# Gathered rows of a mixture-of-experts layer: fp16 halves turned by DMA instead of fp32 rows turned by TensorE

**Trace summary.** How to read it: one execution, slowest core, us unless ns; L and a number is a source line. 1 busy time by engine, 2 the same in 40 slices (tenths; PEclk the granted TensorE clock), 3 DMA queues, 4 the chain that set the end, 5 groups by cost and what they waited for, 6 DMA issues and landing times.

```text
span 550.6 us, 13032 instructions
## 1 busy us (share of the span) xinstructions
PE 529.0 (96%) x4164; PEld 343.7 (62%) x4164; DVE 400.0 (73%) x892; ACT 307.4 (56%) x592; POOL 248.3 (45%) x242
## 2 busy tenths in 40 slices
PE   5998999999899999999899999999999999999897
PEld 2667787565556565666566666666666656556454
DVE  0387788967887776576888888888888845587666
ACT  3546677762245654544577777777777753233231
POOL 3001133144157787773444344434443105777771
PEclk9999999999999999999999999999999999999999
DMA  8996766659006210101233333333334312555452
GB/s 209 328 382 237 242 202 206 211 164 329 3 17 195 58 41 0 40 2 47 91 116 108 103 101 115 106 100 106 108 108 98 77 58 69 181 159 158 144 162 87
DMA packets 53436, 72.55 MB, mean 132 GB/s; under 512 B 8048, under 2 KB 43440, under 8 KB 53376
## 3 DMA queue, kind: packets, MB, share of 16 engines
q1 hardware_dynamic: 44048, 51.23, 28.7%
q0 software_dynamic: 8608, 17.91, 12.1%
q10 hardware_dynamic: 720, 2.62, 1.3%
HBM read 49.64 MB, written 22.09 MB: 130 GB/s over the span
## 4 chain that ended last, share of the span: by engine, by line
PE 79%; DVE 7%; DMA 5%; issue 3%; POOL 3%; ACT 3%; SPq 0%; DVEq 0%; ACTq 0%; POOLq 0%
PE bank L1478 22%; PE bank L1574 17%; PE bank L1499 12%; PE bank L1600 9%; PE bank L1584 4%; DMA ROWS<-yrow,posi 3%; PE bank L1558 3%; PE bank L1312 3%; POOL ROWS L583 2%; PE bank L1373 2%; PE bank L1339 2%; DVE st L847 1%; PE bank L1353 1%; PE bank L1361 1%; DVE X L1089 1%
## 5 line engine op out<-in xcount | busy, mean ns | idle before, releaser
L1478 PE MATMUL bank<-XTC,WS 128*128 128x512 f16 x768 | 176.4, 379 | 1.6 <-DMA XTC<-xtd 1.1
L1478 PEld LDWEIGHTS bank<-XTC,WS 128*128 128x128 f16 x768 | 74.7, 98 | 80.6 <-DVE WS L925 1.3
L566 POOL DMA_INDIRECT ROWS<-xrow,idx x72 | 77.7, 1080 | 101.8 <-PE bank L1558 88.9
L1574 PE MATMUL bank<-WR,XTB 128*64 x432 | 100.1, 381 | 0.5 <-DVE STAGE L1221 0.5
L1574 PE MATMUL bank<-STAGE,XTB 128*64 128x512 f16 x432 | 100.1, 381 | 0.0
L549 POOL DMA_INDIRECT slot_token<-tokid,sloti x64 | 72.2, 1129 | 34.9 <-issue 19.2
L793 ACT ACTIVATE STAGE<-WR 128x1024 f16 x72 | 76.8, 1066 | 17.9 <-PE bank L1600 17.6
L583 POOL DMA_INDIRECT ROWS<-yrow,posi x64 | 62.8, 981 | 48.1 <-DMA yrow<-ROWS 28.9
L715 ACT ACTIVATE SIL<-bank 128x512 f32<-128x512 f32 x63 | 37.6, 596 | 73.0 <-PE bank L1478 71.8
L1574 PEld LDWEIGHTS bank<-WR,XTB 128*64 128x64 f16 x432 | 44.7, 110 | 43.5 <-issue 7.1
L1499 PE MATMUL bank<-WS,GS 128*128 128x256 f16 x516 | 63.4, 273 | 0.7 <-DVE X L1089 0.7
(11 more groups left out here) (171 smaller groups left out, 844.6 us busy)
## 6 DMA issues: line engine op xcount, KB each, us to landing
WR<-in_routed_w SPq DMA_DIRECT2D x39, 256.0 KB, 4.6
yrow<-ROWS SPq DMA_DIRECT2D x72, 128.0 KB, 1.7
X<-in_x SPq DMA_DIRECT2D x4, 1024.0 KB, 13.4
xrow<-STAGE SPq DMA_DIRECT2D x8, 512.0 KB, 4.8
xtd<-STAGE SPq DMA_DIRECT2D x8, 512.0 KB, 3.0
out<-X SPq DMA_DIRECT2D x7, 512.0 KB, 3.4
WR<-in_shared_w SPq DMA_DIRECT2D x3, 1024.0 KB, 14.2
XTC<-xtd ACTq DMA_DIRECT2D x5, 512.0 KB, 3.3
```

Source lines behind the costliest of these rows:

```text
L566: pool.indirect_dma_start(out=XG[:, u, :], out_offset=None, in_=xrow, in_offset=bass.IndirectOffsetOnAxis(ap=idx[:, b:b + 1].bitcast(U32), ...
L1478: last = pe.matmul(acc[:, :], WS[:, wx, at:at + P], XTC[:, u, xx, k, :], start=(k == 0 and m == 0), stop=(k == KD - 1 and m == 2))
L1574: last = pe.matmul(bank[u][part, :], XTB[:, b % 4, xx, k, part], w[s], start=(k == 0 and m == 0), stop=(k == KD - 1 and m == 2), tile_posi ...
```

**Old kernel.**

| what | before |
|---|---|
| median of three runs | 552.53 us |
| the profiled execution | 552.41 us, span 550.6 us |
| granted TensorE clock | 0.994 |
| TensorE busy | 529.0 us (96%), 4164 matmuls |
| VectorE busy | 400.0 us (73%) |
| ScalarE busy | 307.4 us (56%) |
| GpSimd busy | 248.3 us (45%) |
| chain that ended last | TensorE 79%, VectorE 7%, DMA 5% |
| of it the block transposes, line 1558 | 3% |
| DMA | 72.55 MB, mean 132 GB/s |

**Task.**

```python
x = x + tanh(g_xattn[0]) * xattn(layernorm(x), ctx_768, ...)
h = layernorm(x)
shared_out = (silu(h @ shared_w1) * (h @ shared_w2)) @ shared_w3        # 256 -> 1024 -> 256
scores = sigmoid(h @ router_w)                                          # 16 experts
_, top_idx = top_k(scores + expert_bias, 2)
gates = one_hot(top_idx) summed, times the scores
routed = sum over experts e of gates[:, e] * (silu(h @ w1[e]) * (h @ w2[e])) @ w3[e]   # 256 -> 256 -> 256
x = x + tanh(g_ffn[0]) * (shared_out + routed)
```

**Change tried.**

`xrow` now holds each token's two fp16 halves side by side (1 KB a row, as before). SyncE fills it during the shared steps: for each chunk four DMA transposes of 128 x 512 fp16 turn the stored halves of `xtd` back into rows (`XR`, over `ROWS`), and a store puts them out. In the blocks a gathered block is turned by one DMA transpose from `XG` to `XTB`, on SyncE; the transposes of TensorE and the cuts of ScalarE and VectorE for these rows are gone. ScalarE issues the stores of `yrow`.

```diff
-    xrow = nc.dram_tensor("xrow", (TOK, D), F32, kind="Internal").ap()
+    xrow = nc.dram_tensor("xrow", (TOK, 2 * D), F16, kind="Internal").ap()
...
-        XG = ROWS[:, 0:4, :]
+        XG = ROWS[:, 0:4, :].rearrange("p t d -> p (t d)").bitcast(F16).rearrange("p (t n) -> p t n", t=4)
+        XR = ROWS[:, :, :].rearrange("p t d -> p (t d)").bitcast(F16).rearrange("p (u t n) -> p u t n", u=2, t=TPC)
...
             def store_chunk(c):
-                sp.wait_ge(xl2, c + 1)
-                sp.dma_start(xrow_tiles[:, ds(c * TPC, TPC), :], XL2).then_inc(st_rows, 16)
                 sp.wait_ge(hl2, c + 1)
...
-            sp.wait_ge(routed_ok, 1)
-            for m in range(LATE, E - 1):
-                load_raw(m)
+            def turn_chunk(c):
+                if c >= 2:
+                    sp.wait_ge(st_rows, (c - 1) * 16)
+                for m in range(2 * KD):
+                    sp.dma_start_transpose(XR[:, c % 2, :, m * P:(m + 1) * P],
+                                           xtd[c * P:(c + 1) * P, m * CW:(m + 1) * CW]).then_inc(xr_in[c % 2], 16)
+            def store_rows(c):
+                sp.wait_ge(xr_in[c % 2], (c // 2 + 1) * (2 * KD * 16))
+                sp.dma_start(xrow_tiles[:, c * TPC:(c + 1) * TPC, :], XR[:, c % 2, :, :]).then_inc(st_rows, 16)
+            sp.wait_ge(v_mm, 4)
+            turn_chunk(0)
+            for c in range(NC):
+                if c + 1 < NC:
+                    turn_chunk(c + 1)
+                store_rows(c)
+                if c == NC // 2:
+                    sp.wait_ge(routed_ok, 1)
+                    for m in range(LATE, E - 1):
+                        load_raw(m)
             sp.wait_ge(w_lo, 2 * EARLY + 2)
             load_raw(E - 1)
-            def store_block(i, u):
...
+            def turn_block(b):
+                u = b % 4
+                sp.wait_ge(xg[u], 16 * (b // 4 + 1))
+                if b >= 4:
+                    sp.wait_ge(b_h, b - 3)
+                sp.dma_start_transpose(XTB[:, u, :, :, :].rearrange("p a k n -> p (a k) n"), XG[:, u, :])\
+                    .then_inc(xt_in[u], 16)
...
             def fetch(b):                                  # GpSimd
                 if b >= 4:
-                    pool.wait_ge(b_tx, b - 3)
+                    pool.wait_ge(xt_in[u], b // 4 * 16)
...
+            def store_block(b):                            # ScalarE, for b - 2 and b - 1 behind the g_hi of b + 1
+                u = b % 4
+                act.wait_ge(b_yev, b + 1)
+                act.dma_start(yrow[b * P:(b + 1) * P, :], YS[:, u, :]).then_inc(st_y[u], 16)
...
-            def block_transpose(b):                        # TensorE
...
             def block_hidden(b, e):
-                pe.wait_ge(b_xlo, b + 1)
+                pe.wait_ge(xt_in[b % 4], 16 * (b // 4 + 1))
```

More of the change, by code:

```diff
@@ L219, in flamingo_block @@
         SHARED_ROWS = (bank[3], bank[4])
-        XB = (bank[2], bank[5])
         GB = (bank[3], bank[6])
@@ L287, in flamingo_block @@
         lt_out = sem("lt_out")
+        xr_in = [sem(f"xr_in{i}") for i in range(2)]
         st_rows = sem("st_rows")
@@ L319, in flamingo_block @@
         xg = [sem(f"xg{i}") for i in range(4)]
-        b_tx = sem("b_tx")
-        b_xhi = sem("b_xhi")
-        b_xlo = sem("b_xlo")
+        xt_in = [sem(f"xt_in{i}") for i in range(4)]
         b_h = sem("b_h")
@@ L451, in _ @@
                                      xtd[u * P:(u + 1) * P, :]).then_inc(ld_xtc[u], 16)
-            sp.wait_ge(st_rows, NC * 16)
             sp.wait_ge(st_xt, NC * 16)
@@ L458, in _ @@
                 load_raw(m)
-            sp.wait_ge(routed_ok, 1)
-            for m in range(LATE, E - 1):
-                load_raw(m)
+            def turn_chunk(c):
[17 more added lines that the diff above has]
+                        load_raw(m)
             sp.wait_ge(w_lo, 2 * EARLY + 2)
             load_raw(E - 1)
-            def store_block(i, u):
[L466 to L473, removed]
+            def turn_block(b):
[5 more added lines that the diff above has]
+                    .then_inc(xt_in[u], 16)
+            for b in range(NRUN):
+                turn_block(b)
             sp.wait_ge(s_h, (NC - 2) * J)
@@ L571, in _ @@
                 fetch(b)
-            pool.wait_ge(b_tx, NRUN)
             for u in range(4):
+                pool.wait_ge(xt_in[u], blocks_in_slot(u) * 16)
                 pool.wait_ge(st_y[u], blocks_in_slot(u) * 16)
@@ L767, in _ @@
                                   xtd[(c + 2) * P:(c + 3) * P, :]).then_inc(ld_xtc[c % 2], 16)
[L769 to L774, removed]
             def r_silu(b, u, first=False):
@@ L795, in _ @@
             act.wait_ge(s_g, NSE)
-            x_hi(0)
-            x_hi(1)
             act.wait_ge(routed_ok, 1)
             act.wait_ge(w_lo, 2 * E)
+            w = act.value_load(blk_word[0:1, ds(NW, 1)])
+            odd_second(0, w, True)
+            odd_second(1, w, True)
             for b in range(0, NRUN, 2):
@@ L802, in _ @@
                 r_silu(b + 1, 1, b == 0)
[L803 to L808, removed]
+                if b > 0:
+                    if b % 4 == 0:
+                        w = act.value_load(blk_word[0:1, ds(NW + b // 4, 1)])
+                    odd_second(b, w)
                 g_hi(b, 0, b == 0)
                 g_hi(b + 1, 1, b == 0)
[L811 to L814, removed]
+                if b > 0:
+                    store_block(b - 2)
+                    store_block(b - 1)
+                    odd_second(b + 1, w)
             act.wait_ge(b_g, NRUN)
@@ L818, in _ @@
                 silu(n, n % J)
+                if n == NSE:
+                    store_block(NRUN - 2)
                 hidden_hi(n, n % J)
+                if n == NSE:
+                    store_block(NRUN - 1)
             n, a = NC * J - 1, (J - 1) % 2
@@ L914, in normalise2 @@
                     dve.wait_ge(t2, c * 2)
-                    dve.wait_ge(st_rows, c * 16)
                 for k in range(TPC):
@@ L1190, in _ @@
                 half += CUTS[n]
[L1193 to L1196, removed]
             def gated(b, u, first=False):
@@ L1224, in _ @@
             w = dve.value_load(blk_word[0:1, ds(NW, 1)])
-            x_lo(0)
             odd_first(0, w, True)
-            x_lo(1)
             odd_first(1, w, True)
@@ L1246, in _ @@
                 g_lo(b + 1, 1)
-                if b + 4 < NRUN:
-                    x_lo(b + 4)
-                    x_lo(b + 5)
             dve.wait_ge(b_tg, NRUN)
@@ L1550, in weights @@
                     .rearrange("p a n -> p (a n)")
-            def block_transpose(b):
[L1553 to L1559, removed]
             def block_hidden(b, e):
                 u = b % 2
-                pe.wait_ge(b_xlo, b + 1)
+                pe.wait_ge(xt_in[b % 4], 16 * (b // 4 + 1))
                 pe.wait_ge(odd_w12, b + 1)
@@ L1606, in _ @@
             pe.wait_ge(s_g, NSE)
-            block_transpose(0)
             late_rows(NSE - 1)
-            block_transpose(1)
             pe.wait_ge(routed_ok, 1)
@@ L1617, in _ @@
                 if b == 0:
-                    block_transpose(2)
-                    block_transpose(3)
                     pe.wait_ge(s_base, NCA + 1)
@@ L1625, in _ @@
                 hidden_transpose(b + 1)
-                if b + 4 < NRUN:
-                    block_transpose(b + 4)
-                    block_transpose(b + 5)
             hidden(NSE, (NCA + 1) % 2, 0, load=(NCA + 1) // 2 * 16 + 16)
```

**Outcome.** Faster: a run takes 3.3% less time than it did.

The changed kernel took 534.8 us (median of 9 runs, 531.49 to 536.76) against 552.21 us of the kernel before on the same chip (10 runs): ratio 0.9674, 95% interval 0.9648 to 0.9701, a gain of 17.4 us between the medians and of about 18 by the ratio. The profiled execution has a span of 535.2 us for 550.6 us, so the two traces differ by 15.4 us; it took 536.98 us itself, 2 us above the median.

What follows compares the result with a forecast made beforehand. The prediction took TensorE to set the pace in the routed blocks. From 552.5 us it took 17 for the transposes and 1 at the blocks' start, and added 2 for ScalarE's stores: about 537 us, range 531 to 568.

Steps and rivals of the forecast that it cites:

- TensorE is what bounds the blocks, and its 144 transposes lie on the chain: Routed blocks: half of eight transposes per pair go, about 0.5 us a pair, 16 to 18 us over 36 pairs.
- The DMA transpose, for which no row of the kernel before had a price, at 1 to 2 us a block: Blocks and shared steps: a DMA transpose of 128 KB likeliest takes 1 to 2 us, so both bounds hold.
- both bounds of the prediction: Blocks: SyncE must turn 128 KB every 2.28 us; a transpose may take up to about 5 us from wait to landing.
- the bound there: Shared steps: 32 transposes and eight stores fit between about 131 us and the first gather at about 244 us, 3.5 us each.
- The other side, in which the transposes set the pace: Blocks: a 128 KB transpose costs 3 us or more; 35 us longer, ending near 590 us; slower by over 0.5%: chance 0.29.
- One to two microseconds lost on ScalarE, because it takes over the stores: Blocks: 72 stores bring ScalarE's sum to some 4.4 us, just below a 4.55 us pair; 1 to 2 us of gain lost.
- One microsecond at the start of the blocks: Start of the blocks: 1 us gained there, and nothing else gained before the blocks.

**Why the prediction was right.**

**TensorE is what bounds the blocks, and its 144 transposes lie on the chain: right, sized 2 us too high.** The prediction took 0.5 us off each of 36 pairs of blocks, 16 to 18 us in all. A pair went from 5.04 to 4.61 us, 0.43 us, in 34 of the pairs, near 15 us in all (the transposes of blocks 0 and 1 stood ahead of the first pair, which began at 264.0 us in both traces). The mechanism held. The term was too large because half of the 1.02 us between the products is not the share of the block transposes: they take 0.44 us on the chain, the hidden rows' ones 0.59. This is the main cause of the measured gain of 18 us. The changed kernel with only TensorE's transposes put back, of a constant tile that nobody reads, took 552.9 us against 557.25 us of the kernel before, ratio 0.992 for the 0.967 of the changed kernel: about 14 of the 18 us went back with this work alone, while ScalarE's and VectorE's cuts stayed away. The remaining 4 us are read in the traces as the first pair (1.4 us) and the tail (some 2 us), below.

**The DMA transpose, for which no row of the kernel before had a price, at 1 to 2 us a block: right, and nearer to the edge than it looks.** It holds SyncE's queue for 1.20 us (median; the mean is 1.30) and lands in 4.4 us, inside both bounds of the prediction (2.28 us a block, about 5 us from wait to landing), though the slowest landing, 5.7 us, is over the second. In the shared steps the last of the chunks' rows is issued 47 us before the first gather. The prediction had set that gather at about 244 us; it is at 250.8 us in the kernel before, so the bound there was a little wider than it counted. The other side, in which the transposes set the pace, is a real one: with each transpose split in two, at the same bytes, the queue was held 1.25 us by each half, a block took 2.8 us, and the kernel took 572 us, ratio 1.028. The prediction priced that side at 3 us a block and an end near 590 us; its cause was named rightly (the issue), and at 2.8 us a block the block stage took 202 us for 182, as its way of counting gives. Its range, which ended at 568 us, did not cover that side.

**One to two microseconds lost on ScalarE, because it takes over the stores: a loss was right, its reason was wrong.** The prediction argued it from a sum of 4.4 us of work in a pair of 4.55 us. That sum counts overlapping instructions twice: over ten even pairs of the changed kernel ScalarE is busy 3.3 us a pair, and two store issues add about 0.8 us, so about 0.5 us of the 4.61 is spare. What the trace shows is single store issues of up to 1.8 us where the median is 0.34; one of 1.62 us moved the silu, VectorE's weight copy and the next pair by 0.6 us. The block stage lost 3.2 us in one execution and 1.1 in another to this; with the stores issued by SyncE it lost at most 0.4 us in two. In the total that is 2.6 us between medians, within the uncertainty.

**One microsecond at the start of the blocks: the start itself did not move, the first pair did.** The blocks began at 264.0 us in both traces. The first pair took 4.1 us instead of 5.9, of which 0.44 us are transposes. The other 1.4 us were a wait of TensorE's own transposes for VectorE's subtractions, which had to free their banks and stood late in its queue: with the transposes of the constant tile put back, which wait for nothing, the first pair took 4.5 us.

**Missing from the prediction: 2 us in the tail.** From the first return gather (GpSimd's first gather of the routed rows for the sum) to the end the kernels take the same, 92.9 us before and 92.7 us after; GpSimd's 64 gathers, about 1.3 us apart, fill 81 to 83 us of that stretch. What changed is how soon the first one starts after the issue of the last store: 2.7 us for 4.7 us. It is not the engine that issues the store: the kernel before with the last two stores on ScalarE still waited 4.5 us (ratio 0.999). In both of these slow cases a code load of 16 KB held one DMA engine for 1.4 to 1.6 us, and the last eight rows of the store moved only behind it, 3.2 to 3.4 us after the store's issue instead of 1.5. This is read from the traces and fits six others without a 16 KB load there; no run moved the load alone.

So the parts of the forecast missed by more than its total, and the closeness of 537 to 534.8 us is partly luck. In the two traces, which differ by 15.4 us, the transposes gave near 15 us where the prediction had 17; the first pair and the tail gave 1.4 and about 2.3 us where it had 1; and ScalarE's late issues took 3.2 us where it had 2. The profiled execution also was 2 us above the median, and ScalarE's loss differs from one execution to the next.

**What to carry to other kernels.**

Where one engine is full over a long stage, what is taken off it is worth its time on the chain (here 0.44 of 5.04 us a pair), however much the other engines are relieved besides; to prove that, put only that work back, on data nobody reads. A transpose given to the DMA must, at sizes like these (64 and 128 KB), be counted in instructions of its queue and not in bytes: put more into each one, and count with the mean, since a few took twice the median. Before a store is moved to a compute engine to make room, look at the longest issue and not at the median. And a DMA lands when its last packet does: when a wait for one store is 2 us too long, look for another packet on the same DMA engines.

**What the runs showed of the hardware.**

- A DMA transpose cost the issuing queue 1.20 us at 128 KB and 1.25 us at 64 KB (medians), against 0.33 us for a plain store of 128 KB, and the longest took 2.4 us. At 1.2 us a piece, 128 KB is 109 GB/s of SyncE's queue. The Trainium skill, "DMA: Bandwidth & Descriptors", section "Latency and other measured facts", gives a DMA transpose an effective 261 GB/s with a non-contiguous middle dimension, as measured on one kernel, and more for the contiguous case; at these sizes the trace shows less, since the instruction and not the bytes sets the rate: half the bytes held the queue as long.
- The obvious way round the queue's rate is to split the transposes over two issuing engines. The Trainium skill, "DMA: Bandwidth & Descriptors", section "Rules for kernel authors", does not allow them in flight together: transposes of two queues must be serialized, the second waiting for the completion semaphore of the first, or they can silently corrupt each other. No run here shows that.
- The transposes and the last gathers of a slot form one loop, yet with the DMA engines 74 to 77% busy in the blocks all pairs but a few stayed at 4.61 us (31 of 36 in the changed kernel; 35 and 33 in the two traces with the stores on SyncE), and the gathers' and transposes' landing times did not reach TensorE's chain.
- A plain store of 128 KB held the issuing queue 0.33 us in the median and up to 1.50 us on SyncE in the kernel before, 0.34 and up to 1.80 us on ScalarE beside the transposes, and 0.42 and up to 1.78 us on SyncE between them. A long issue is no property of ScalarE; there it stands in the way of computing work.
- A single code load of 16 KB took 1.63 us (1.42 us in a second kernel), and during it the last 8 KB of a 128 KB store did not move; the store landed after 3.8 us instead of 1.7.
